# Final normalisation moved from the end of the kernel into the last eight passes

## The chip, the cores and the metric

The kernel runs on one core of a Trainium2 chip. The metric is the device time of one execution in microseconds (us), as the median of three runs. The engines named below are TensorE (PE, with its weight loads as PEld), VectorE (DVE), ScalarE (ACT), GpSimd (POOL) and SyncE (SP), which issues the DMAs.

## The reference, cut to what matters

The input is 16 sequences of 128 tokens with 128 features. Three blocks follow one another, each with a residual and a normalisation around it:

```python
x = _layernorm(x + _L0_attn_ref(x, ...))          # linear attention, one layer
x = _layernorm(x + _L0_xattn_ref(x, ctx_2048, ...))  # cross attention, one layer
x = _layernorm(x + _L0_ffn_ref(x, ...))           # six layers, below

def _L0_ffn_ref(x, ...):
    for i in range(DEPTH):                         # DEPTH = 6
        x = attn_layer(shift_tokens(x), ...) + x   # local attention, 16 heads of 64, windows of 32
        x = ffn_layer(shift_tokens(x), ...) + x    # layernorm, gated GELU of width 341
    return x

def _layernorm(x, axis=-1, eps=1e-05):
    m = jnp.mean(x, axis=axis, keepdims=True)
    v = jnp.var(x, axis=axis, keepdims=True)
    return (x - m) / jnp.sqrt(v + eps)
```

The change is about the last line of the three: the normalisation of x + ffn(x), over the features of each token, where x on the left is the input of the six layers and is kept until then. A token's result needs nothing of the other tokens, so a sequence (a batch) can be normalised as soon as its sixth layer is done.

## The kernel before

All activations stay in SBUF: tile x holds tokens on partitions and [batch, feature] along the free dimension, and tile ybuf, of the same shape, holds the kept input of the six layers (ACT copies it there, semaphore `kept`, before the passes begin).

The six layers are 48 passes, eight to a layer (PASSES, LPASS). A pass takes two batches (PAIR) in four quarters k = 0 to 3: each batch in two halves of eight heads, a "unit" each. The engines run the passes as a software pipeline. In quarter k PE projects unit k (`project_qka`, `project_qkb`, `project_v`, all through the helper `three`, lines L1601 to L1603), scores the unit of the quarter before, weighs the values of the unit two before and projects the output of the unit three before. The FFN of a pair runs two passes behind its attention: its statistics (`ff_stats`) stand at the end of k=3, its apply (`ff_apply`, L1065) in k=0 of the next pass, its matmuls in k=0 to k=2, and its residual (`residual_ff`, L1043) at the end of k=2. So the last layer's pairs get their final x in passes 42 to 49; passes 48 and 49 are the drain, in which no unit is projected.

`passes` sets this order for each engine: passes 0 and 1 unrolled, then loops (for engines with work between layers, one loop over five layers of eight passes and one of six passes, 42 to 47), then passes 48 and 49 unrolled. Every engine has its own `body(p)`, in which its instructions stand in a fixed order by quarter, and engines meet only through semaphores.

What DVE does in a quarter, in its own order: `rotate` (L988) the queries, sums of squares (L996), `rotate` the keys, sums, `weigh` (L1019, L1022), `row_max3` (L1005), `less_max3` (L1011), then the residuals (L1043 at k=2, `residual_wo` L1037) and at k=3 `ff_stats` (L1050, L1055, L1058). PE's `project_v` waits for the first rotation of its unit, because it writes the bank that this rotation reads. POOL adds the rotated halves (L708), scales them (L716), splits a weight chunk at k=2 (`split_wq`, L689), copies a half of x at k=3 (`first_half`, L730), and takes the power -0.5 of the variances (`rsqrt_of`, L660). SP issues eight DMAs per unit for the windows of the values (`windows`, L561), which wait for `u_v`, as well as loads of x (L540, L542), of lnz (`load_z`, L549) and of weights (`next_weights`, L579 and L491).

After the passes the final normalisation goes over four groups of four batches:

```python
            with dve.Fori(0, GROUPS) as g:
                xs = x[:, bass.ds(g * G, G), :]
                dve.wait_ge(ln_out, g + LN_FINAL)
                dve.tensor_tensor(lnz[:, :, :], xs, ybuf[:, bass.ds(g * G, G), :], ALU.add).then_inc(last_z, 1)
                dve.wait_ge(last_z, g + 1)
                norm(g + (LN_FINAL + 1), zg, xg(g), 1e-5)
```

`norm` takes four bn_stats (L790), four bn_aggr (L795), adds epsilon (L798), waits for POOL's power and applies mean and scale into x (L805). SP stores each group (L620).

Of the kernel before, what the change touches and what calls it, by code (L numbers as in the profile page):

```python
# [26 lines left out]
ALU = mybir.AluOpType  # L27
# [3 lines left out]
P = 128  # L31
B = 16
# [17 lines left out]
G = 4  # L50
GROUPS = B // G
# [9 lines left out]
PAIR = 2  # L61
PASSES = LAYERS * B // PAIR
LPASS = B // PAIR
# [37 lines left out]
def bound(v, hi):  # L101
    return v if isinstance(v, int) else v.with_bounds(min_val=0, max_val=hi)
# [35 lines left out]
def live_ff(t, back):  # L138
    return not isinstance(t, int) or 0 <= t - back < PASSES


def passes(eng, body, between=None):

    for t in range(2):
        body(t)
    if between is None:
        with eng.Fori(2, PASSES) as t:
            body(t)
    else:
        with eng.Fori(0, LAYERS - 1) as l:  # L150
            between(l)
            with eng.Fori(0, LPASS) as g:
                body(l * LPASS + (g + 2))
        between(LAYERS - 1)
        with eng.Fori(0, LPASS - 2) as g:
            body(g + ((LAYERS - 1) * LPASS + 2))
    for t in range(PASSES, PASSES + 2):
        body(t)


def build(nc, t, out):
    ctx = ExitStack()
    early = ExitStack()
    with ctx:
        def sb(name, shape, dt=F32):
            return ctx.enter_context(nc.sbuf_tensor(name, shape, dt))

        def sem(name):
            return ctx.enter_context(nc.semaphore(name))
# [20 lines left out]
        lns2 = sb("lns2", [P, D])  # L190
        lnb2 = sb("lnb2", [P, D])
        ybuf = sb("ybuf", [P, B, D])

        rot_cs = sb("rot_cs", [P, 2, 2, DH])
        qks_all = sb("qks_all", [P, LAYERS, 2, DH])
# [207 lines left out]
        post2 = sem("post2")  # L403
        kept = sem("kept")
        last_z = sem("last_z")
        tab_done = sem("tab_done")
        vec_done = sem("vec_done")
        wq_hi = sem("wq_hi")
# [50 lines left out]
        def _(sp):  # L459
# [123 lines left out]
                sp.sem_inc(sp_go, 1)  # L583
                load_wq(bound(p + (LPASS + 1), LPASS * (LAYERS + 1)))

            def body(p):
                for k in range(UPER):
                    at = Unit(p, k)
                    if live(p, k, 0):
                        windows(at)  # L590
                        if at.half == 1 and not (isinstance(p, int) and p >= PASSES - 1):
                            ahead(at, p)
                    if k == 1 and live_ff(p, 1):
                        load_z(Unit(p, -3), 0)
                    if k == 2 and live_ff(p, 1):
                        load_z(Unit(p, -1), 1)
                    if k == 3 and live(p, k, 0):
                        next_weights(p)

            def between(l):  # L600
                if not isinstance(l, int):
# [11 lines left out]
            for b in range(2):  # L613
                sp.wait_ge(x3_ps, b + 1)
                load_x(b + 2, b)
            passes(sp, body, between)
            ov = out.rearrange("b p d -> p b d")
            for g in range(GROUPS):
                sp.wait_ge(ln_out, LN_FINAL + g + 1)
                sp.dma_start(ov[:, g * G:(g + 1) * G, :], x[:, g * G:(g + 1) * G, :]).then_inc(st_out, 16)  # L620
            sp.wait_ge(ld_wq, 16 * (LPASS + 1 + PASSES))
            sp.wait_ge(ld_w1, 16 * LAYERS)
            sp.wait_ge(ld_wo, 16 * (1 + PASSES))
            sp.wait_ge(ld_w2, 16 * 3 * LAYERS)
            sp.wait_ge(st_out, 16 * GROUPS)


        @block.gpsimd
        def _(pool):
# [105 lines left out]
                pool.tensor_tensor(xfTl[:, :, :], xfT[:, :, :], xfTh[:, :, :].bitcast(F32), ALU.subtract  # L735
                                   ).then_inc(f_split, 1)

            def body(p):
                for k in range(UPER):
                    if k == 1 and live_ff(p, 2):  # L740
                        split_xf(Ff(p, 2))
                    at = Unit(p, k)
                    if live(p, k, 0):
                        add(at, 0, u_rota, u_sca, u_adda)
                        add(at, 1, u_rotb, u_scb, u_addb)
                    if k == 3 and live_ff(p, 1):
                        first_half(Ff(p, 1), Unit(p, -1))
                    if live(p, k, 0):
                        scale(at, 0, u_adda, u_ta_ps, u_sca)
                        scale(at, 1, u_addb, u_tb_ps, u_scb)  # L750
                        if at.half == 1:
                            xT_low(at.bpair, nx(at, 2))
                        if k == 2:
                            split_wq(p + LPASS, bound(((p >> 3) + 1) & 1, 1), bound(p % LPASS, LPASS - 1))
                    if k == 3 and live_ff(p, 1):
                        rsqrt_of(Ff(p, 1).n + LN_FF)

# [8 lines left out]
                                       ).then_inc(tab_done, 1)  # L766
            xT_low(0, 1)
            xT_low(1, 2)
            passes(pool, body, between)
            with pool.Fori(0, GROUPS) as n:  # L770
                rsqrt_of(n + (LN_FINAL + 1))


        @block.vector
        def _(dve):
# [297 lines left out]
                dve.scalar_tensor_tensor(hT[0:cn, j, :], FABG[j][0:cn, 0:PAIR * P], b1a[0:cn, j:j + 1],  # L1073
                                         hT[0:cn, j, :], ALU.add, ALU.mult).then_inc(f_h, 1)

            def body(p):
                for k in range(UPER):
                    if k == 2 and live(p, k, 3):
                        take_oT(Unit(p, k - 3))
                    if k == 2 and live_ff(p, 2):  # L1080
                        gated(Ff(p, 2), 0)
                        gated(Ff(p, 2), 1)
                    at = Unit(p, k)
                    if live(p, k, 0):
                        rotate(at, 0, QKB[at.half], u_sqa, u_adda, u_rota)
                    if k == 2 and live_ff(p, 2):
                        gated(Ff(p, 2), 2)
                    if live(p, k, 0):
                        dve.wait_ge(u_ssq, nu(at, 1))
                        square_sums(at, 0)  # L1090
                        rotate(at, 1, QKB[1 - at.half], u_sqb, u_addb, u_rotb)
                        square_sums(at, 1)
                    if k == 0 and live_ff(p, 2):
                        ff_apply(Ff(p, 2))
                    if live(p, k, 2):
                        weigh(Unit(p, k - 2))
                    if live(p, k, 1):
                        row_max3(Unit(p, k - 1))
                        less_max3(Unit(p, k - 1))
                    if k == 2 and live_ff(p, 2):  # L1100
                        if live(p, k, 3):
                            dve.wait_ge(u_y_ps, nu(Unit(p, k - 3)))
                        residual_ff(Ff(p, 2))
                    if live(p, k, 3):
                        residual_wo(Unit(p, k - 3))
                    if k == 3 and live_ff(p, 1):
                        ff_stats(Ff(p, 1))

            def between(l):

# [1 line left out]
                dve.wait_ge(vec_done, l + 1)  # L1112
                dve.sem_inc(dve_go, 1)

            passes(dve, body, between)
            dve.wait_ge(f_x, FCREDIT + PASSES)
            for slot in range(2):
                dve.wait_ge(ld_xin[slot], 32 * (LAYERS * B // 2 + 2))

            dve.wait_ge(kept, GROUPS)  # L1120
            with dve.Fori(0, GROUPS) as g:
                xs = x[:, bass.ds(g * G, G), :]
                dve.wait_ge(ln_out, g + LN_FINAL)
                dve.tensor_tensor(lnz[:, :, :], xs, ybuf[:, bass.ds(g * G, G), :], ALU.add).then_inc(last_z, 1)
                dve.wait_ge(last_z, g + 1)
                norm(g + (LN_FINAL + 1), zg, xg(g), 1e-5)


        @block.scalar
# [675 lines left out]
NVEC = 2 + 2 * FB  # L1805
LN_POST2 = 2 * GROUPS
LN_FF = 4 * GROUPS
LN_FINAL = LN_FF + PASSES

INPUTS = ["x", "ctx_2048", "L0_attn_gamma", "L0_attn_beta", "L0_attn_Wqkv", "L0_attn_Wout", "L0_xattn_Wq",  # L1810
          "L0_xattn_Wkv", "L0_xattn_null_kv", "L0_xattn_Wout", "L0_xattn_ln_scale", "L0_xattn_ln_bias",
# [60 lines left out]
```

## Time and profile before

| | |
|---|---|
| median of 3 runs | 2074.8 us (2073.15 to 2075.99) |
| profiled execution, its own time | 2077.68 us |
| its span, first to last instruction | 2075.6 us |
| TensorE's mean granted clock | 0.959 of full speed |
| busy | PE 91%, DVE 75%, ACT 70%, POOL 56% of the span |

The profile is of one execution. In the rows a time is counted from the span's start. "Busy" is an engine's share of the span; idle time on an engine that sets nothing costs nothing. A matmul's end is modelled, so busy times of PE are read by the stage and not by the instruction.

### The profile page before, as it was taken

How to read it: one execution, taken by the hardware profiler on the slowest of the kernel's cores; microseconds unless marked ns; L12 is line 12 of the kernel's file. 1: busy time of each engine (PE TensorE's matmuls, PEld its weight loads, DVE VectorE, ACT ScalarE, POOL GpSimd, SP SyncE). 2: the span in 40 equal slices, each digit the busy share in tenths (PEclk: the TensorE clock that was granted, in tenths of full speed). 3: DMA queues.
4: the chain of work that ended last, by engine and by line, in shares of the span. 5: the costliest groups of instructions: out<-in, count | busy, mean ns of one | idle time of the engine just before them, and what ended most of it. 6: DMA issues, size and time to landing. Idle time of an engine off the chain costs nothing.

```text
span 2075.6 us, 94754 instructions
## 1 busy us (share of the span) xinstructions
PE 1894.7 (91%) x35512; PEld 1559.6 (75%) x35512; DVE 1562.9 (75%) x3105; ACT 1442.9 (70%) x3337; POOL 1166.1 (56%) x1208
## 2 busy tenths in 40 slices
PE   5599999468999999999999999999999999999993
PEld 3488888346787878888787887778787887878872
DVE  4444444666888888888888888888888888888883
ACT  1155555355787878788787877878877887877871
POOL 1011111365667676766767676676767667676661
PEclk7699999769999999999999999999999999999996
DMA  4000000022222222222232222322223222222220
GB/s 128 3 6 5 3 5 5 19 54 75 68 76 66 74 76 73 71 69 74 70 78 73 69 74 69 80 69 73 72 67 82 69 71 73 71 70 69 75 68 26
DMA packets 178533, 125.43 MB, mean 60 GB/s; under 512 B 67413, under 2 KB 177214, under 8 KB 178238
## 3 DMA queue, kind: packets, MB, share of 16 engines
q1 hardware_dynamic: 178494, 124.93, 23.4%
q8 instruction: 22, 0.36, 0.1%
q14 instruction: 17, 0.14, 0.0%
HBM read 24.66 MB, written 1.05 MB: 12 GB/s over the span
## 4 chain that ended last, share of the span: by engine, by line
PE 60%; DVE 16%; issue 13%; ACT 4%; POOL 1%; DVEq 1%; DMA 0%; ACTq 0%; POOLq 0%; SPq 0%
PE psum L1601 6%; PE psum L1689 6%; PE psum L1603 5%; DVE rt L988 5%; PE psum L1602 5%; PE psum L1626 4%; PE psum L1672 4%; PE psum L1680 4%; PE psum L1648 4%; PE psum L1720 4%; DVE lnx L1065 3%; PE psum L1552 3%; PE psum L1559 2%; PE psum L1659 2%; DVE ssq L996 2%
## 5 line engine op out<-in xcount | busy, mean ns | idle before, releaser
L708 POOL TENSOR_TENSOR ra<-rt 128x512 f32<-128x512 f32 x384 | 492.5, 1283 | 433.1 <-DVE rt L988 433.0
L988 DVE TENSOR_TENSOR rt<-psum,rot_tab 128x1024 f32<-128x1024 f32 x384 | 468.2, 1219 | 135.5 <-ACT sq L1279 135.5
L716 POOL TENSOR_TENSOR qks<-ra,rn 128x512 f32<-128x512 f32 x384 | 392.9, 1045 | 69.3 <-ACT rn L1320 64.4
L1601 PE MATMUL psum<-wh,xTh 128*128 (+1 forms) x576 | 281.0, 488 | 3.0 <-DVE rt L988 0.8
L996 DVE TENSOR_REDUCE ssq<-sq 128x8 f32<-128x512 f32 x384 | 259.2, 675 | 0.0
L1279 ACT ACTIVATE sq<-psum 128x512 f32<-128x512 f32 x384 | 230.0, 599 | 27.1 <-PE psum L1603 21.7
L1626 PE MATMUL psum<-ident,qks 128*128 128x128 f32 x1536 | 237.7, 278 | 0.8 <-POOL qks L716 0.6
L1284 ACT ACTIVATE qkT<-psum 128x512 f32<-128x512 f32 x384 | 231.6, 603 | 2.5 <-PE psum L1626 2.3
L1603 PE MATMUL psum<-wh,xTl 128*128 (+1 forms) x576 | 229.8, 399 | 0.0
L1689 PE MATMUL psum<-wo,oT 128*128 (+1 forms) x1536 | 220.4, 287 | 8.4 <-issue 2.7
L1602 PE MATMUL psum<-wl,xTh 128*128 (+1 forms) x576 | 227.5, 395 | 0.0
L1689 PEld LDWEIGHTS psum<-wo,oT 128*128 128x128 f32 x1536 | 188.9, 193 | 27.7 <-issue 22.9
L1626 PEld LDWEIGHTS psum<-ident,qks 128*128 128x128 f32 x1536 | 173.5, 141 | 13.7 <-POOL qks L716 1.5
L1672 PEld LDWEIGHTS psum<-vw,pT 64*32 64x32 f32 x12288 | 139.9, 105 | 58.2 <-issue 57.7
L1672 PE MATMUL psum<-vw,pT 64*32 64x65 f32 x12288 | 171.7, 225 | 1.2 <-ACT pT L1296 1.2
L1648 PE MATMUL psum<-qkT 64*32 64x64 f32 (+1 forms) x12288 | 163.4, 220 | 8.0 <-issue 8.0
L1325 ACT ACTIVATE pr<-pr 128x512 f32<-128x512 f32 x192 | 120.2, 626 | 58.2 <-DVE pr L1011 58.2
L1290 ACT ACTIVATE oT<-psum 128x512 f32<-128x512 f32 x144 | 86.0, 597 | 88.8 <-PE psum L1680 88.8
L670 POOL TENSOR_TENSOR pr<-pr,rden 128x312 f32<-128x312 f32 x64 | 45.3, 707 | 181.3 <-DVE rden L915 181.3
L1648 PEld LDWEIGHTS psum<-qkT 64*32 64x32 f32 x12288 | 137.0, 104 | 9.3 <-issue 9.1
L660 POOL TENSOR_TENSOR lnrs<-lnvar,half 128x4 f32<-128x4 f32 x68 | 70.2, 1033 | 127.9 <-DVE lnvar L798 117.2
L1301 ACT ACTIVATE v<-psum 128x512 f32<-128x512 f32 x192 | 115.0, 599 | 34.0 <-PE psum L1603 34.0
(159 smaller groups left out, 4140.7 us busy)
## 6 DMA issues: line engine op xcount, KB each, us to landing
vw<-v SPq DMA_DIRECT2D x1152, 65.0 KB, 2.0
vw<-v SPq DMA_DIRECT2D x384, 32.5 KB, 1.8
wst<-in_w_qkv_chunks SPq DMA_DIRECT2D x57, 192.0 KB, 2.3
xin<-x SPq DMA_DIRECT2D x100, 32.0 KB
xin<-x SPq DMA_DIRECT2D x100, 31.8 KB
wo<-in_w_o_chunks SPq DMA_DIRECT2D x48, 64.0 KB, 2.4
lnz<-x SPq DMA_DIRECT2D x96, 31.8 KB
wkv<-in_L_xattn_Wkv SPq DMA_DIRECT2D x1, 2048.0 KB, 10.3
```

The lines of the kernel that those rows point to most:

```text
L708: pool.tensor_tensor(halves(ra[:, ab, :]), halves(rt[:, ab, 0, :]), halves(rt[:, ab, 1, :])[:, :, ::-1, :], ALU.add).then_inc(add_done, 1)
L716: pool.tensor_tensor(qks[:, ab, :].rearrange("p (g d) -> p g d", d=DH), ra[:, ab, :].rearrange("p (g d) -> p g d", d=DH), rn[:, ab, :].uns ...
L988: dve.tensor_tensor(rt[:, ab, :, :].rearrange("p c (a h d) -> p c a h d", h=HQ, d=DH), qk_bank.rearrange("p (a h d) -> p a h d", h=HQ, d=D ...
L996: ins = dve.tensor_reduce(ssq[:, ab, :], sq[:, ab, :].rearrange("p (g d) -> p g d", d=DH), AX.X, ALU.add)
L1284: act.activation(qkT[:, ab, :, :], TB_.rearrange("p (j t) -> p j t", t=P), ACT.Copy).then_inc(qkT_done, 1)
L1601: pe.matmul(ps, xh, whi, start=True, stop=False)
L1602: pe.matmul(ps, xh, wlo, start=False, stop=False)
L1603: return pe.matmul(ps, xl, whi, start=False, stop=True)
L1626: mm = pe.transpose(TB_[:, j * P:(j + 1) * P], qks[:, ab, j * P:(j + 1) * P], ident[:, :])
L1648: mm = pe.matmul(S3[w * WINDOW:(w + 1) * WINDOW, e, r, lo * WINDOW:2 * WINDOW], qkT[d, r // 2, r % 2, w * WINDOW:(w + 1) * WINDOW], qkT[d, ...
L1672: mm = pe.matmul(O3[w * WINDOW:(w + 1) * WINDOW, e, r, :], pT[j, 0, r, w * WINDOW:(w + 1) * WINDOW], vw[j, at.half, w, r, :], start=True, ...
L1689: mm = pe.matmul(TB_[:, 0:D], oT[:, 0, j, :], wo[:, at_batch(at.slot, 1), j, :].rearrange("p o n -> p (o n)"), start=(r == 0), stop=(r == ...
```

## The change

In the last eight passes (42 to 49) every engine that takes part runs a body with an ending. DVE adds the kept rows to the pair's final x, two batches, and takes statistics and variance at the end of k=2 (`last_sum`); POOL takes the power at the end of its k=2; DVE applies mean and scale at the end of k=3 (`last_apply`), into ybuf, whose kept rows of that pair are no longer needed; SP stores the pair from ybuf at the end of its k=3. The intermediate sum lies in the second half of lnz, and four small tiles hold the statistics. The loop over four groups, its powers on POOL and its stores on SP are gone. DVE's wait on `kept` moves ahead of the passes. PE's and ACT's programs stay as they are.

```diff
@@ def passes(eng, body, between=None, ending=None):
+    body = body if ending is None else ending
+    if between is not None or ending is not None:
         with eng.Fori(0, LPASS - 2) as g:
             body(g + ((LAYERS - 1) * LPASS + 2))
     for t in range(PASSES, PASSES + 2):
@@ sync
+                    if k == 3 and ending:
+                        store(Ff(p, 2))
...
+            def store(ff):
+
+                sp.wait_ge(last_out, ff.n - (PASSES - LPASS))
+                sp.sem_inc(sp_go, 1)
+                sp.dma_start(ov[:, at_batch(ff.batch, PAIR), :], ybuf[:, at_batch(ff.batch, PAIR), :]).then_inc(st_out, 16)
...
-            for g in range(GROUPS):
-                sp.wait_ge(ln_out, LN_FINAL + g + 1)
-                sp.dma_start(ov[:, g * G:(g + 1) * G, :], x[:, g * G:(g + 1) * G, :]).then_inc(st_out, 16)
@@ gpsimd
+                    if k == 2 and ending:
+                        pool.wait_ge(last_var, Ff(p, 2).n - (PASSES - LPASS))
+                        pool.tensor_tensor(frs[:, :], fvar[:, :], half[:, 0:PAIR], ALU.pow).then_inc(last_rs, 1)
...
-            with pool.Fori(0, GROUPS) as n:
-                rsqrt_of(n + (LN_FINAL + 1))
@@ vector
+            def last_sum(ff):
+
+                n = ff.n - (PASSES - LPASS)
+                dve.wait_ge(f_x, ff.n + FCREDIT)
+                dve.sem_inc(dve_go, 1)
+                one = lnz[:, PAIR:2 * PAIR, :]
+                dve.tensor_tensor(one, x[:, at_batch(ff.batch, PAIR), :], ybuf[:, at_batch(ff.batch, PAIR), :], ALU.add
+                                  ).then_inc(last_z, 1)
+                dve.wait_ge(last_z, n)
+                dve.sem_inc(dve_go, 1)
+                for j in range(PAIR):
+                    ins = dve.bn_stats(fstat[:, j, :], lnz[:, PAIR + j, :])
+                ins.then_inc(last_stats, 1)
+                dve.wait_ge(last_stats, n)
+                dve.sem_inc(dve_go, 1)
+                for j in range(PAIR):
+                    ins = dve.bn_aggr(fmv[:, j, :], fstat[:, j, :])
+                ins.then_inc(last_mv, 1)
+                dve.wait_ge(last_mv, n)
+                dve.tensor_scalar(fvar[:, :].unsqueeze(2), fmv[:, :, 1:2], lneps[:, 0:1], None, ALU.add
+                                  ).then_inc(last_var, 1)
+
+            def last_apply(ff):
+
+                dve.wait_ge(last_rs, ff.n - (PASSES - LPASS))
+                for j in range(PAIR):
+                    b = bound(ff.batch + j, B - 1)
+                    ins = dve.tensor_scalar(ybuf[:, at_batch(b, 1), :].rearrange("p o d -> p (o d)"),
+                                            lnz[:, PAIR + j, :], fmv[:, j, 0:1], frs[:, j:j + 1],
+                                            ALU.subtract, ALU.mult)
+                ins.then_inc(last_out, 1)
...
+                    if k == 2 and ending:
+                        last_sum(Ff(p, 2))
+                    if k == 3 and ending:
+                        last_apply(Ff(p, 2))
...
+            dve.wait_ge(kept, GROUPS)
+            passes(dve, body, between, ending)
...
-            dve.wait_ge(kept, GROUPS)
-            with dve.Fori(0, GROUPS) as g:
-                xs = x[:, bass.ds(g * G, G), :]
-                dve.wait_ge(ln_out, g + LN_FINAL)
-                dve.tensor_tensor(lnz[:, :, :], xs, ybuf[:, bass.ds(g * G, G), :], ALU.add).then_inc(last_z, 1)
-                dve.wait_ge(last_z, g + 1)
-                norm(g + (LN_FINAL + 1), zg, xg(g), 1e-5)
```

## Rows read from the trace of the kernel before

**Rows 1.** Windows, pass 45: us; busy PE, PEld, DVE, ACT, POOL; clock; DMA; GB/s.

```profile
1944.40:1977.00 32.60, 32.14 (x688) 26.36 (x687) 27.80 (x48) 26.11 (x55) 22.16 (x23) 1.00 0.28 71
```

**Rows 2.** Timeline of the kernel's end: start us, us, engine, line, what.

```profile
2053.41 0.42 DVE L1043 TENSOR_TENSOR x<-x,psum 128x256 f32<-128x256 f32 x1 [1.70 <-PE psum L1720]
2054.20 0.69 DVE L1124 TENSOR_TENSOR lnz<-x,ybuf 128x512 f32 x1 [0.36 <-DVE x L1043]
...
2058.88 0.69 DVE L1124 TENSOR_TENSOR lnz<-x,ybuf 128x512 f32 x1 [0.17 <-DVE x L805]
...
2071.66 1.11 DVE L805 TENSOR_SCALAR x<-lnz,lnmv,lnrs 128x128 f32 x4 [1.12 <-POOL lnrs L660]
```

**Rows 3.** Timeline of the first drain pass, 48, and its last FFN statistics.

```profile
2040.89 0.49 DVE L1050 BATCH_NORM_STATS2 lnstat<-lnz 128x6 f32<-128x128 f32 x2 [3.54 <-DMA lnz<-x]
2041.53 0.25 DVE L1055 BATCH_NORM_AGGREGATE lnmv<-lnstat 128x2 f32<-128x6 f32 x2 [0.15 <-DVE lnstat L1050]
2041.81 0.23 DVE L1058 TENSOR_SCALAR lnvar<-lnmv,lneps 128x4 f32<-128x4 f32 x1
2042.12 1.01 POOL L660 TENSOR_TENSOR lnrs<-lnvar,half 128x4 f32<-128x4 f32 x1 [4.42 <-DVE lnvar L1058]
2043.17 0.60 DVE L1065 TENSOR_SCALAR lnx<-lnz,lnmv,lnrs 128x128 f32<-128x128 f32 x2 [1.12 <-POOL lnrs L660]
```

**Rows 4.** Timeline of DVE alone, end of k=2 of pass 45 to k=0.

```profile
1944.78 0.28 DVE L1037 TENSOR_TENSOR x<-x,psum 128x128 f32 x1
1946.03 1.22 DVE L988 TENSOR_TENSOR rt<-psum,rot_tab 128x1024 f32<-128x1024 f32 x1 [0.97 <-ACT sq L1279]
...
1951.84 0.48 DVE L1050 BATCH_NORM_STATS2 lnstat<-lnz 128x6 f32<-128x128 f32 x2
1952.75 0.41 DVE L1058 TENSOR_SCALAR lnvar<-lnmv,lneps 128x4 f32<-128x4 f32 x1
1953.56 1.23 DVE L988 TENSOR_TENSOR rt<-psum,rot_tab 128x1024 f32<-128x1024 f32 x1 [0.40 <-ACT sq L1279]
...
1957.02 1.18 DVE L1065 TENSOR_SCALAR lnx<-lnz,lnmv,lnrs 128x128 f32<-128x128 f32 x2
```

**Rows 5.** Timeline of POOL alone around the same stretch.

```profile
1943.26 2.04 POOL L716 TENSOR_TENSOR qks<-ra,rn 128x512 f32<-128x512 f32 x2 [0.65 <-ACT rn L1320]
1945.27 1.02 POOL L689 TENSOR_TENSOR wl<-wst,wh 128x384 f32 x1
```

**Rows 6.** Timeline of earlier stages: DVE and POOL side by side.

```profile
394.39 1.01 POOL L660 TENSOR_TENSOR lnrs<-lnvar,half 128x4 f32<-128x4 f32 x1 [3.84 <-DVE lnvar L798]
394.50 0.69 DVE L961 TENSOR_TENSOR lnz<-lnx,x 128x512 f32<-128x512 f32 x1 [0.19 <-issue]
...
398.57 0.68 DVE L952 TENSOR_TENSOR lnx<-lnx,lns 128x512 f32<-128x512 f32 x1
398.74 1.39 POOL L660 TENSOR_TENSOR lnrs<-lnvar,half 128x4 f32<-128x4 f32 x1 [2.39 <-DVE lnvar L798]
...
423.55 0.99 POOL L689 TENSOR_TENSOR wl<-wst,wh 128x384 f32 x1
423.61 1.00 DVE L805 TENSOR_SCALAR x<-lnz,lnmv,lnrs 128x128 f32<-128x128 f32 x1 [1.12 <-POOL lnrs L660]
...
424.50 0.86 POOL L765 TENSOR_TENSOR rot_tab<-rot_cs,qks_all 128x128 f32<-128x128 f32 x2
```

**Rows 7.** Timeline of PE's weight loads: first load of project_v at k=3, 0, 2.

```profile
1947.44 0.19 PEld L1601 LDWEIGHTS psum<-wh,xTh 128*128 128x128 f32 x1
...
1954.92 0.19 PEld L1601 LDWEIGHTS psum<-wh,xTh 128*128 128x128 f32 x1 [0.18 <-issue]
...
1971.84 0.19 PEld L1601 LDWEIGHTS psum<-wh,xTh 128*128 128x128 f32 x1 [0.22 <-DVE rt L988]
```

**Rows 8.** Timeline of SP's issues and their reader on PE, passes 45 and 46.

```profile
1958.79 10.83 SPq L561 DMA_DIRECT2D vw<-v  x16
...
1972.74 0.86 PE L1672 MATMUL psum<-vw,pT 64*32 64x65 f32 x64
```

More of the change, by code:

```diff
@@ L139, in live_ff, with passes @@
     return not isinstance(t, int) or 0 <= t - back < PASSES
-def passes(eng, body, between=None):
+def passes(eng, body, between=None, ending=None):
     for t in range(2):
         body(t)
-    if between is None:
+    if between is None and ending is None:
         with eng.Fori(2, PASSES) as t:
+            body(t)
+    elif between is None:
+        with eng.Fori(2, PASSES - LPASS + 2) as t:
             body(t)
@@ L192, in build @@
         ybuf = sb("ybuf", [P, B, D])
+        fstat = sb("fstat", [P, PAIR, 6])
+        fmv = sb("fmv", [P, PAIR, 2])
+        fvar = sb("fvar", [P, PAIR])
+        frs = sb("frs", [P, PAIR])
         rot_cs = sb("rot_cs", [P, 2, 2, DH])
@@ L405, in build @@
         last_z = sem("last_z")
+        last_stats = sem("last_stats")
+        last_mv = sem("last_mv")
+        last_var = sem("last_var")
+        last_rs = sem("last_rs")
+        last_out = sem("last_out")
         tab_done = sem("tab_done")
@@ L584, in next_weights, with body @@
                 load_wq(bound(p + (LPASS + 1), LPASS * (LAYERS + 1)))
-            def body(p):
+            def body(p, ending=False):
                 for k in range(UPER):
@@ L615, in _, with ending @@
                 load_x(b + 2, b)
-            passes(sp, body, between)
+            def store(ff):
+                sp.wait_ge(last_out, ff.n - (PASSES - LPASS))
+                sp.sem_inc(sp_go, 1)
+                sp.dma_start(ov[:, at_batch(ff.batch, PAIR), :], ybuf[:, at_batch(ff.batch, PAIR), :]).then_inc(st_out, 16)
+            def ending(p):
+                body(p, True)
             ov = out.rearrange("b p d -> p b d")
-            for g in range(GROUPS):
-                sp.wait_ge(ln_out, LN_FINAL + g + 1)
-                sp.dma_start(ov[:, g * G:(g + 1) * G, :], x[:, g * G:(g + 1) * G, :]).then_inc(st_out, 16)
+            passes(sp, body, between, ending)
             sp.wait_ge(ld_wq, 16 * (LPASS + 1 + PASSES))
@@ L624, in _ @@
             sp.wait_ge(ld_w2, 16 * 3 * LAYERS)
-            sp.wait_ge(st_out, 16 * GROUPS)
+            sp.wait_ge(st_out, 16 * LPASS)
         @block.gpsimd
@@ L736, in split_xf, with body @@
                                    ).then_inc(f_split, 1)
-            def body(p):
+            def body(p, ending=False):
                 for k in range(UPER):
@@ L768, in _, with ending @@
             xT_low(1, 2)
-            passes(pool, body, between)
-            with pool.Fori(0, GROUPS) as n:
-                rsqrt_of(n + (LN_FINAL + 1))
+            def ending(p):
+                body(p, True)
+            passes(pool, body, between, ending)
         @block.vector
@@ L1074, in gated, with body @@
                                          hT[0:cn, j, :], ALU.add, ALU.mult).then_inc(f_h, 1)
-            def body(p):
+            def last_sum(ff):
[26 more added lines that the diff above has]
+                ins.then_inc(last_out, 1)
+            def body(p, ending=False):
                 for k in range(UPER):
@@ L1113, in between, with ending @@
                 dve.sem_inc(dve_go, 1)
-            passes(dve, body, between)
+            def ending(p):
+                body(p, True)
+            dve.wait_ge(kept, GROUPS)
+            passes(dve, body, between, ending)
             dve.wait_ge(f_x, FCREDIT + PASSES)
@@ L1807 @@
 LN_FF = 4 * GROUPS
-LN_FINAL = LN_FF + PASSES
 INPUTS = ["x", "ctx_2048", "L0_attn_gamma", "L0_attn_beta", "L0_attn_Wqkv", "L0_attn_Wout", "L0_xattn_Wq",
```

## The prediction

> **What bounds the kernel now.** I read the page's busy line first (in the table above): TensorE leads with 91% of the span. The windows by pass then give the stage this change enters: a pass of the last layer lasts 32.60 us, PE busy 32.14 and DVE 27.80 of it [rows 1]. So PE sets a pass's length and DVE has some 4.8 us to spare, and the question is where that spare time lies. The timeline of the end shows the second stage, in which PE does nothing: the last residual of the FFN (L1043) ends at 2053.83, and then four groups go one after the other through add, statistics, POOL's power and apply, each 4.68 us after the one before (2054.20 to 2058.88), each waiting 1.12 us for POOL. The last apply ends at 2072.77, and the span ends 2.83 us later, behind the last store [rows 2].
>
> **What the new tail costs.** Six pairs (passes 42 to 47) and, in the first drain pass, a seventh are normalised earlier; after pass 49's residual only one pair is left. From the end of L1043: 0.37 to the add (as now), 0.42 for 128x256 (L1043 has that shape and time), a gap of 0.14, two bn_stats 0.48, 0.14, two bn_aggr 0.25, 0.04, the variance 0.23, 0.08 to POOL, the power 1.01, 0.04, two applies 0.60 (the DVE and POOL durations and gaps of the first drain pass [rows 3]). That is 3.80; with 2.83 for the store, 6.63 us. The power has half as many columns and the store half the bytes, but I keep both at the full price; they could be only shorter. Now it is 2075.60 - 2053.83 = 21.77. **Gain 15.14 us.**
>
> **What goes into each pass.** `last_sum` stands at the end of DVE's quarter k=2 and `last_apply` at the end of k=3, so what counts is DVE's idle time directly behind each. Behind k=2 DVE idles 0.97 us before the rotation (L988) of k=3; behind k=3, 0.40 before that of the next k=0 [rows 4]. In between it runs without a break for 7.1 us. So of the 4.8 us spare, only 0.97 + 0.40 can take the new work.
>
> `last_sum`: its wait on f_x is met, since L1037 runs after L1043. From L1037's end at 1945.06: add 0.42, 0.14, statistics 0.48, 0.14, aggregates 0.25, 0.04, variance 0.23, 0.03 to the rotation, and 0.04 to start: 1.77. To this I add a hold. The add reads two tiles in SBUF while POOL is in the middle of its scale (L716, until 1945.30), with split_wq (L689) queued right behind [rows 5]. How the two disturb each other is shown elsewhere: POOL's power beside the two-tile multiply L952 took 1.39 instead of 1.01, and DVE's first apply beside split_wq lasted 1.00, to that instruction's end, and ended at 424.61 although POOL's next one had begun at 424.50 [rows 6]. So the add waits until about 1945.32, 0.22 later. Sum 1.99; less 0.97, the rotation of k=3 comes 1.02 us late. Without a hold 0.80; held behind split_wq as well (1.02), 2.04.
>
> Does PE wait for that rotation? project_v of k=3 loads its weights at 1947.44, and the rotation ended at 1947.25; project_v of k=0 loads at 1954.92 after a rotation that ended at 1954.79, with 0.18 idle before; that of k=2 is released by it outright [rows 4, 7]. From end to load takes up to 0.13, so k=3 has about 0.1 us of cover and k=0 none. PE loses 1.02 - 0.1 = 0.9 at k=3, and what PE loses it doesn't get back, as it is busy 32.14 of 32.60.
>
> The same rule is in the Trainium skill, GPSIMD Engine Reference, Key points: GpSimd shares its SBUF interfaces with VectorE and contends with its instructions that read two SBUF tiles or use both ports. It speaks against this change, for by it every add, variance and apply that falls beside a long POOL instruction is held. The rows agree, and by the rule taken at its worst the sum would be that of the fourth case below.
>
> `last_apply`: POOL's power for it starts when the variance is done, about 1947.1, and ends before POOL's next add may start (the rotation must end first, at 1948.3), so POOL loses nothing and the apply needn't wait. The two applies cost 0.60 alone and 1.18 beside a POOL instruction [rows 3, 4]. Beside them POOL runs the FFN's power; beside such a power the two-tile add L961 took its usual 0.69 [rows 6], so I take 0.60 and keep 1.18 as the bound. Less the 0.40 idle, plus the 0.1 of cover that PE used up: 0.3 more at k=0, where PE has no cover.
>
> So a pass costs 0.9 + 0.3. k=3 is paid six times (5 x 0.9 and 1.0 in pass 47, where PE waits for DVE's pr outright), k=0 five times, since the first drain pass has no projections: 5.5 + 1.5 = **7.0 us**.
>
> **Queues and the drain.** SP comes to the store behind next_weights and ahead of the windows of k=0, which start at 1958.79; the apply ends near 1955, so SP doesn't wait there. The sixteen issues of those windows and of k=1's go back to back for 10.83 us, 0.68 each, so the store costs the first eight about one such issue. They then end near 1964.9 instead of 1964.2, land at most 2.83 later (the time of the last store with all that follows it), and their reader, weighted_v3, comes at 1972.74: 5 us of cover [rows 2, 8]. With that gone, PE would wait for the windows. Moved ahead of the passes is the wait on `kept`; DVE's first work there waits for ACT, whose copies come first in its own order: nothing. In drain pass 48 POOL's new power stands before its copy for the next statistics (L730, 128x128, which would then end near 2040.6), but these wait until 2040.89 for a DMA anyway: hidden by 0.3 [rows 3]. There, however, the applies start just ahead of the FFN's power, which is on the path (DVE waits 1.12 for it), and hold it as L952 did: **0.35**, between 0 and 0.4 [rows 3, 6].
>
> **Sum.** -15.14 + 7.0 + 0.35 = -7.8 us. The profiled execution took 2077.68 (span 2075.60 and 2.08 around it), so 2069.9 for such a one; it lies 2.9 above the median of the runs, 2074.8, from which I forecast **2067.0 us**.
>
> **Rivals.**
> 1. The forecast, bounds of its own: without the hold (6 x 0.22 less) 2065.7; with the applies at 1.18 in each pass (5 x 0.58 more) 2069.9. Chance 0.60.
> 2. All hidden: PE makes the time up, because its waits on k=0, k=2 and on "issue" move rather than add. Only 0.35 is paid: 2074.8 - 14.8 = 2060.0. For it speaks DVE's spare 4.8 us; against it, that the loads of project_v at three of four quarters follow their rotation within 0.2 us [rows 7]. 0.14.
> 3. POOL wins at the boundary and the add waits for split_wq too: 1.02 a pass more, 6.1 in all: 2073.1, within measurement of before. For it: POOL's L689 starts the moment L716 ends. Against it: DVE got in between POOL's queued instructions in [rows 6]. 0.18.
> 4. Slower: the shared reads, at their worst. Add held for a full split_wq (+0.80 on the 0.22), variance held 0.18 (0.41 against 0.23 [rows 3, 4]), each apply at the 1.00 of the held first one [rows 6] instead of 0.30 (+1.4), and POOL in turn held by DVE so that its scale, and the transposes behind it, are late by another instruction (1.0). That is 3.4 a pass on the 1.2: 6 x 4.6 = 27.6 against 14.8, so 2087.6. It decides once a pass costs more than 14.8 / 6 = 2.5. Against it: the statistics L1050 take 0.48 in a pass, with POOL at work, and 0.49 in the drain without [rows 3, 4]. 0.08.
>
> **Range and chances.** What tells from no change here is about 0.2%, 4.1 us. From 2060.0 (case 2) to 2073.1 (case 3) leaves out case 4 and edges, under 2 in 10; the forecast's own range is 2065.7 to 2069.9. Faster: cases 1 and 2 and a little of 3: 0.76. Within 0.2%: most of 3: 0.16. Slower: 0.08.
>
> **What would show it.** In the profile after: one add of 128x256 per pass in the last eight; passes 42 to 47 at 33.5 to 34.0 us instead of 32.60; before k=3's rotation no idle time; project_v of k=3 and k=0 waiting for DVE; some 6.6 us from the last residual to the span's end; the windows later, but no wait for them. I am wrong if the passes stay at 32.6 (case 2), if the new add lasts over 1 us (cases 3 and 4), or if the applies wait for POOL's power.

## The result and the profile after

| | median of the runs | beside it, the kernel before | ratio |
|---|---|---|---|
| after, first comparison | 2064.83 us (2060.89 to 2066.31, 6 runs) | 2073.98 (2070.18 to 2075.99, 6 runs) | 0.9957 [0.9946, 0.9969] |
| after, second comparison | 2062.17 (2054.88 to 2069.33, 6 runs) | 2075.69 (2071.01 to 2078.62, 11 runs) | 0.9929 [0.9911, 0.9947] |

The kernel is 9 to 14 us faster; 2067.0 had been forecast, between 2060.0 and 2073.1. The profiled execution of after took 2060.89, its span is 2058.74, 16.9 shorter than that of before.

**The end.** Timeline of the kernel's end, after: start us, us, engine, line, what, and in brackets the idle time before it and who ended it.

```profile
2052.63 0.42 DVE L1071 TENSOR_TENSOR x<-x,psum 128x256 f32<-128x256 f32 x1 [1.70 <-PE psum L1780]
2053.20 0.42 DVE L1110 TENSOR_TENSOR lnz<-x,ybuf 128x256 f32<-128x256 f32 x1
...
2054.68 0.23 DVE L1123 TENSOR_SCALAR fvar<-fmv,lneps 128x2 f32<-128x2 f32 x1
2054.99 0.70 POOL L781 TENSOR_TENSOR frs<-fvar,half 128x2 f32<-128x2 f32 x1 [9.27 <-DVE fvar L1123]
2055.72 0.60 DVE L1131 TENSOR_SCALAR ybuf<-lnz,fmv,frs 128x128 f32<-128x128 f32 x2 [0.81 <-POOL frs L781]
2056.41 0.39 SPq L638 DMA_DIRECT2D out_y<-ybuf  x1
```

Against [rows 2]: one pair is left behind the last residual (L1071, ends 2053.05), and the span ends 5.69 us behind it, where it was 21.77. The end gives 16.08 us.

**A pass.** Windows of pass 45 from residual to residual, after, with the columns of [rows 1].

```profile
1942.58:1976.24 33.66, 32.33 (x690) 26.33 (x687) 29.71 (x56) 26.26 (x55) 23.11 (x24) 1.00 0.30 73
```

The pass is 1.06 us longer than in [rows 1], while PE is busy nearly as before: it waits. The five intervals between the residuals of passes 42 to 47 are 33.77, 33.60, 33.66, 33.66 and 33.67, together 168.36 where before has 163.06: 5.30 us. Where PE waits is seen in DVE's timeline and in the first weight loads of `project_v`; first DVE, with POOL's behind it:

```profile
1942.92 0.28 DVE L1065 TENSOR_TENSOR x<-x,psum 128x128 f32 x1
1943.22 0.54 DVE L1110 TENSOR_TENSOR lnz<-x,ybuf 128x256 f32 x1
1943.92 0.49 DVE L1115 BATCH_NORM_STATS2 fstat<-lnz 128x6 f32<-128x128 f32 x2 [0.15 <-DVE lnz L1110]
...
1944.84 0.23 DVE L1123 TENSOR_SCALAR fvar<-fmv,lneps 128x2 f32<-128x2 f32 x1
1945.02 1.23 DVE L1016 TENSOR_TENSOR rt<-psum,rot_tab 128x1024 f32<-128x1024 f32 x1
...
1951.74 0.40 DVE L1086 TENSOR_SCALAR lnvar<-lnmv,lneps 128x4 f32<-128x4 f32 x1
1952.06 0.59 DVE L1131 TENSOR_SCALAR ybuf<-lnz,fmv,frs 128x128 f32 x2
1952.80 1.22 DVE L1016 TENSOR_TENSOR rt<-psum,rot_tab 128x1024 f32<-128x1024 f32 x1 [0.15 <-issue]
...
1941.44 2.05 POOL L740 TENSOR_TENSOR qks<-ra,rn 128x512 f32<-128x512 f32 x2 [0.65 <-ACT rn L1380]
1943.44 1.20 POOL L713 TENSOR_TENSOR wl<-wst,wh 128x384 f32 x1
1945.15 0.71 POOL L781 TENSOR_TENSOR frs<-fvar,half 128x2 f32<-128x2 f32 x1 [0.51 <-DVE fvar L1123]
```

And PE's weight loads of `project_v`, after, at k=3, k=0 and k=2:

```profile
1946.29 0.19 PEld L1661 LDWEIGHTS psum<-wh,xTh 128*128 128x128 f32 x1 [0.67 <-DVE rt L1016]
...
1954.16 0.19 PEld L1661 LDWEIGHTS psum<-wh,xTh 128*128 128x128 f32 x1 [0.59 <-issue]
...
1971.04 0.19 PEld L1661 LDWEIGHTS psum<-wh,xTh 128*128 128x128 f32 x1 [0.16 <-DVE rt L1016]
```

Behind the residual (ends 1943.20) the rotation of k=3 now begins 1.82 us later, where [rows 4] had 0.97 of idle time and nothing else: 0.85 late. Of this PE loses 0.67, where [rows 7] shows no idle time. At k=0 it loses 0.59 where it lost 0.18: 0.41 more. (The profile names no releaser there; but in both kernels, in each of passes 42 to 46, the load comes 0.13 to 0.14 behind the rotation's end, so it is the rotation that it waits for.) 0.67 + 0.41 is the 1.06 of the windows, to 0.02.

**The drain.** Timeline of pass 48, after, with the FFN's statistics and the power as in [rows 3]:

```profile
2040.21 0.49 DVE L1078 BATCH_NORM_STATS2 lnstat<-lnz 128x6 f32<-128x128 f32 x2 [1.86 <-DMA lnz<-x]
...
2041.27 0.60 DVE L1131 TENSOR_SCALAR ybuf<-lnz,fmv,frs 128x128 f32<-128x128 f32 x2
...
2041.44 1.03 POOL L684 TENSOR_TENSOR lnrs<-lnvar,half 128x4 f32<-128x4 f32 x1 [2.07 <-DVE lnvar L1086]
```

The applies run beside POOL's power, and it takes 1.03 us, against 1.01.

**What the profile shows besides.** In pass 47 `project_v` of k=3 waits 0.68 for DVE (PE's load, after):

```profile
2013.62 0.19 PEld L1661 LDWEIGHTS psum<-wh,xTh 128*128 128x128 f32 x1 [0.68 <-DVE rt L1016]
```

So the change accounts for -16.08 at the end, 5.30 in five passes, 0.68 in pass 47 and 0.02 for the power in the drain: -10.1 us. The two profiled spans differ by 16.9. Of the rest, 5.2 lies ahead of the first pass's residual, which comes at 524.32 instead of 529.49, and some 1.7 in the drain, which is 42.72 long instead of 43.72 in spite of the 0.68. Both go with TensorE's granted clock, the third number from the end of a row of windows. In the drain, between the same two waits of PE in pass 48, before and then after:

```profile
2024.61:2034.22 9.61, 6.72 (x98) 6.14 (x99) 3.05 (x7) 3.30 (x5) 0.00 (x0) 0.82 0.05 15
```

```profile
2025.49:2033.54 8.05, 5.16 (x98) 4.61 (x99) 3.05 (x7) 3.30 (x5) 0.00 (x0) 1.00 0.11 32
```

The same work of PE takes 1.56 less busy time, and the stretch is 1.56 shorter: that is most of the 1.7. Windows of an early stretch, before and then after:

```profile
400.00:450.00 50.00, 15.16 (x105) 9.50 (x106) 31.57 (x93) 15.05 (x32) 26.45 (x34) 0.54 0.16 41
```

```profile
400.00:450.00 50.00, 17.80 (x248) 12.05 (x249) 32.45 (x85) 18.25 (x40) 28.03 (x36) 0.61 0.18 45
```

0.54 is close to the lower of the clock's levels (1.2 GHz) for the whole stretch, 0.61 spends more of it at the upper one (2.4 GHz), in code that the change doesn't touch. In this stretch PE is busy 15 to 18 us of 50; in the passes the granted clock is 1.00. Whether the early gain belongs to the change is what the first two runs ask.

### The profile page after: what moved, and what is told of

It reads as the page before. It is cut to its first block, busy times and chain, and to the rows that moved or that the text cites. A ratio compares the mean times of both kernels' runs of the same rounds, so it can differ in the third digit from the quotient of the medians.

```text
span 2058.7 us, 94810 instructions
## 1 busy us (share of the span) xinstructions
PE 1888.3 (92%) x35512; PEld 1552.7 (75%) x35512; DVE 1565.0 (76%) x3109; ACT 1444.8 (70%) x3337; POOL 1169.2 (57%) x1212
## 4 chain that ended last, share of the span: by engine, by line
PE 61%; DVE 16%; issue 12%; ACT 3%; POOL 1%; DVEq 1%; DMA 0%; ACTq 0%; POOLq 0%; SPq 0%
PE psum L1661 7%; PE psum L1663 6%; PE psum L1749 6%; PE psum L1662 6%; DVE rt L1016 5%; PE psum L1686 5%; PE psum L1732 4%; PE psum L1708 4%; PE psum L1740 4%; PE psum L1780 4%; DVE lnx L1093 3%; PE psum L1612 3%; PE psum L1619 2%; DVE ssq L1024 2%; PE psum L1719 2%
## 5 line engine op out<-in xcount | busy, mean ns | idle before, releaser
L740 POOL TENSOR_TENSOR qks<-ra,rn 128x512 f32<-128x512 f32 x384 | 393.0, 1045 | 69.0 <-ACT rn L1380 64.2
L1661 PEld LDWEIGHTS psum<-wh,xTh 128*128 128x128 f32 x576 | 109.8, 191 | 41.7 <-issue 21.0
```

Source lines behind the costliest of these rows:

```text
L740: pool.tensor_tensor(qks[:, ab, :].rearrange("p (g d) -> p g d", d=DH), ra[:, ab, :].rearrange("p (g d) -> p g d", d=DH), rn[:, ab, :].uns ...
L1661: pe.matmul(ps, xh, whi, start=True, stop=False)
```

## The experiments

Per pass, below, means the interval between two FFN residuals among passes 42 to 47. "Before" and "after" are the two kernels.

**1 and 2. Both kernels again.** No edit.

> The changed kernel once more, to part what belongs to the change from what differs between executions. Theory A (place): the change is worth +1.06 us in each of the five whole passes 42 to 46 (33.65 instead of 32.60), nothing certain in the drain, and -16.1 behind the last residual, so 9 to 11 us under the kernel before in the median; the profile shows 33.6 to 33.7 per pass again. The 5.2 us by which the first residual of the FFN came earlier in the first profile (524.3 against 529.5) belongs to the granted clock of that execution and does not repeat. Rival B: the earlier start belongs to the change (the moved wait on the kept rows), then it repeats, and the median is 14 to 17 us under.

> The kernel before, profiled a second time. Theory A: passes of 32.60 us again, 22.2 us from the last residual's start to the span's end; the first residual anywhere between 523 and 531 and the first drain pass at 26 or 27 us, as the granted clock falls out. Rival B: the first residual stands at 529 to 530 again and the drain pass at 27.0, which would make both a gain of the change.

After: 2062.17 us, ratio 0.9929 [0.9911, 0.9947]; its passes take 33.74, 33.65, 33.66, 33.67 and 33.67, and the span ends 5.71 behind the last residual, but the first residual comes at 529.89. Before: 2075.99, passes 32.6, first residual at 527.24. So the price of the pass and the gain at the end repeat to a tenth, and the early gain doesn't. The drain doesn't repeat either: 44.88 long, at a granted clock of 0.97 in pass 48 and 0.50 in pass 49, where the first profile of after has 42.72 at 1.00 and 0.69, and both of before have 43.72 at 0.94 and 0.69.

Over the twelve executions profiled here the first residual lies from 519.2 to 529.9, and at the extremes the granted clock from 400 to 450 us goes with it: 0.68 at 519.2 and 0.53 at 529.9. Early stretch and drain are left out of what follows, which reads passes and the end from the profiles and takes times as a second witness. One thing stays open: the medians of experiments 3, 4, 9 and 10 and of after in this comparison lie 3.4 to 6.2 us further below before than passes, pass 47 and the end account for, those of the first comparison and of experiment 8 do not. Whether the change has a share in the clock of the other stretches, two profiles of before are too few to tell.

**3. Only the last two pairs.** The loop over passes 42 to 47 runs the body without an ending; only passes 48 and 49 normalise and store their pairs. The other 12 batches are neither normalised nor stored.

```diff
+    plain = body
     body = body if ending is None else ending
...
         with eng.Fori(0, LPASS - 2) as g:
-            body(g + ((LAYERS - 1) * LPASS + 2))
+            plain(g + ((LAYERS - 1) * LPASS + 2))
```

> Left out: the first six pairs (12 of 16 batches) are neither normalised nor stored; passes 42 to 47 run as in the kernel before, passes 48 and 49 as in the changed one. Theory A (PE pays for DVE's lateness in passes 42 to 47): passes of 32.60 us, and the median some 6.2 us under the changed kernel (5 x 1.06 and 0.9 in pass 47), 15 to 16 under the kernel before. Rival C (the added work in the passes is hidden and the longer passes have another cause): the same time as the changed kernel within 1 us.

Measured 2055.08 (2051.24 to 2058.99, 5 runs), ratio 0.991 [0.9896, 0.9925], 7.1 below after on the same chip (6.2 expected) and 20.6 below before (15 to 16 expected; its profile has the early first residual of 519.2). The passes are back at 32.58 to 32.65, and so are, at k=0, DVE's idle time ahead of the rotation and PE's wait (DVE's timeline, then PE's loads, of this kernel):

```profile
1944.09 1.23 DVE L1017 TENSOR_TENSOR rt<-psum,rot_tab 128x1024 f32<-128x1024 f32 x1 [0.41 <-ACT sq L1340]
```

```profile
1945.45 0.19 PEld L1662 LDWEIGHTS psum<-wh,xTh 128*128 128x128 f32 x1 [0.18 <-issue]
```

The whole price of a pass comes from the work added to passes 42 to 47, and the end's gain doesn't need it. It doesn't say yet whether the work or its place has the price.

**4. The same work, spread out.** Everything is computed. Only the add stays at the end of k=2; statistics and variance go to the end of the next pass's k=1, POOL's power to the start of its k=2, one apply to either side of the FFN's residual in that k=2, the store one pass later. The core of the edit, on DVE:

```diff
+                    if k == 2 and ending in ('rest', 'last'):
+                        last_apply(Ff(p, 3), [0])
                     if k == 2 and live_ff(p, 2):
...
                         residual_ff(Ff(p, 2))
...
+                    if k == 1 and ending in ('rest', 'last'):
+                        last_stat(Ff(p, 3))
+                    if k == 2 and ending in ('rest', 'last'):
+                        last_apply(Ff(p, 3), [1])
+                    if k == 2 and ending in ('rest', 'last'):
+                        dve.wait_ge(last_out, Ff(p, 3).n - (PASSES - LPASS))
                     if k == 2 and ending:
                         last_sum(Ff(p, 2))
```

> All of the work, in other places of DVE's order: only the add stays at the end of k=2; statistics and variance move to the end of the next pass's k=1, where DVE idles 1.8 us, the power to the start of POOL's k=2, the two applies around that pass's FFN residual, where DVE idles 0.4 and 0.97; the store comes one pass later. The last pair is done as in the changed kernel. Theory A (place): what counts is the idle time behind each piece; passes of 32.6 to 32.9 us, and 4 to 6 us under the changed kernel. Rival D (load: DVE's total work, or the reads shared with POOL, set the price wherever the work stands): passes of 33.4 us or more, and the same time as the changed kernel within 1.5 us.

Measured 2058.55 (2054.3 to 2060.47, 6 runs), ratio 0.9914 [0.99, 0.9928], 3.6 below after's median on the same chip. A pass takes 33.0 (the first, without applies, 32.72), a little more than the 32.6 to 32.9 expected and less than the 33.4 of rival D. The same instructions in other places cost 0.4 instead of 1.06: the price is mainly one of place. What is left shows in DVE's timeline of this kernel, with POOL's split behind it:

```profile
1943.38 0.76 DVE L1123 TENSOR_TENSOR lnz<-x,ybuf 128x256 f32 x1 [0.41 <-DVE ybuf L1148]
1944.07 1.21 DVE L1029 TENSOR_TENSOR rt<-psum,rot_tab 128x1024 f32<-128x1024 f32 x1
...
1942.85 1.01 POOL L720 TENSOR_TENSOR wl<-wst,wh 128x384 f32 x1
```

The add waits 0.41 for the second apply and so begins in the middle of split_wq, and it ends only when that has ended (1943.86).

**5. No applies.** As after, but in passes 42 to 47 DVE leaves out the two applies (those pairs are stored without mean and scale). Its wait for the power and the signal to the store stay.

```diff
                     if k == 3 and ending:
-                        last_apply(Ff(p, 2))
+                        if isinstance(p, int):
+                            last_apply(Ff(p, 2))
+                        else:
+                            dve.wait_ge(last_rs, Ff(p, 2).n - (PASSES - LPASS))
+                            dve.sem_inc(last_out, 1)
```

> Left out: in passes 42 to 47 the two applies of mean and scale (12 of 16 batches are stored as they were kept); sum, statistics, power and store stay. Theory A: the price of k=0 goes (PE idle before project_v of k=0 back from 0.59 to 0.18), that of k=3 stays (0.67): passes of 33.2 to 33.3 us instead of 33.65. Rival D (price by DVE's total work): the applies are 0.6 of 2.4 us of new work, so a quarter of 1.06 goes, 33.4.

Measured once, 2064.5 us; the passes take 33.37 to 33.63, 33.5 in the mean. PE's loads of this kernel, k=3 and k=0:

```profile
1950.45 0.19 PEld L1665 LDWEIGHTS psum<-wh,xTh 128*128 128x128 f32 x1 [0.66 <-DVE rt L1016]
...
1958.14 0.19 PEld L1665 LDWEIGHTS psum<-wh,xTh 128*128 128x128 f32 x1 [0.37 <-issue]
```

The wait at k=3 stays; that at k=0 falls to 0.37 in this pass and to 0.43 or 0.44 in the other four. In the mean of the five it is 0.42, against 0.61 in after and 0.18 in before. So leaving out the applies gives back 0.19 of the 0.43, and the passes miss both expectations (33.2 to 33.3, and 33.4 for the rival). The section on the prediction shows what the rest is.

**6. The add twice.** As after, with a second, useless add of the same two tiles into another buffer beside the first.

```diff
                 one = lnz[:, PAIR:2 * PAIR, :]
+                dve.tensor_tensor(lnx[:, PAIR:2 * PAIR, :], x[:, at_batch(ff.batch, PAIR), :],
+                                  ybuf[:, at_batch(ff.batch, PAIR), :], ALU.add)
```

> The add of kept rows and residual is done twice in each of the last eight passes (the second copy goes into an unused part of another tile). Theory A: the slack at the end of k=2 is used up, so all of the second add (0.35 to 0.45 us) goes to PE: passes of 34.0 to 34.15 us. Rival C (PE's loss has another cause than DVE's lateness): 33.65 as with one add.

Measured once, 2067.93 us. The passes take 34.8, 1.14 more than after's and well above what was expected of 0.42 us of work (34.0 to 34.15). DVE's timeline of this kernel, POOL's split, and PE's load at k=3:

```profile
1946.77 0.52 DVE L1110 TENSOR_TENSOR lnx<-x,ybuf 128x256 f32 x1
1947.21 1.23 DVE L1112 TENSOR_TENSOR lnz<-x,ybuf 128x256 f32 x1
...
1946.96 1.19 POOL L713 TENSOR_TENSOR wl<-wst,wh 128x384 f32 x1
```

```profile
1950.97 0.19 PEld L1663 LDWEIGHTS psum<-wh,xTh 128*128 128x128 f32 x1 [1.79 <-DVE rt L1016]
```

The second add begins behind split_wq, lasts 1.23 and ends 0.29 after it. The expectation failed because it took the add at the time that it has alone. A wait of DVE reaches PE one for one: 1.12 more at k=3.

**7. No split.** As after, but POOL leaves out split_wq in passes 42 to 47, where its result serves no further layer.

```diff
-                        if k == 2:
+                        if k == 2 and ending:
+                            pool.wait_ge(wq_hi, p + (LPASS + 1))
+                            pool.sem_inc(wq_split, 1)
+                        elif k == 2:
```

> Left out: in passes 42 to 47 POOL does not split the weight chunk (the chunks are those of a layer that does not exist, nothing reads them); its semaphore counts on. Theory A with reads shared between DVE and POOL: the add, now 0.54 to 0.55 us, lasts 0.42 again or is held by the scale alone, and passes shorten by at most 0.13, to 33.5 to 33.65. Rival D (shared reads set most of the price): passes of 33.2 us or less.

Measured once, 2063.41 us; the passes stay at 33.66 (33.60 to 33.69). The add, from DVE's timeline of this kernel:

```profile
1946.39 0.51 DVE L1113 TENSOR_TENSOR lnz<-x,ybuf 128x256 f32 x1
```

It is still held, by the scale (L740, which ended at 1946.63), and not by the split. In after it goes first and the split is the one that waits: 1.20 instead of 1.02.

**8. One store.** As after, with one DMA of the whole of ybuf at the end in place of eight in the passes.

```diff
-                    if k == 3 and ending:
-                        store(Ff(p, 2))
...
+            sp.wait_ge(last_out, LPASS)
+            sp.dma_start(ov[:, :, :], ybuf[:, :, :]).then_inc(st_out, 16)
```

> The stores of the eight pairs are replaced by one store of all sixteen batches behind the last apply. Theory A (SP and the DMA queues have cover): passes stay at 33.65 us, and the time grows by what a 1 MB store takes longer than a 128 KB one at the very end, 2 to 5 us over the changed kernel. Rival E (the stores disturb the passes): passes shorten by 0.2 us or more and make up part of it.

Measured 2066.54 (2065.34 to 2067.31, 6 runs), ratio 0.9966 [0.9953, 0.9978]. The passes are 33.66 as with the stores, so these cost nothing there; the span ends 8.90 behind the last residual instead of 5.69, so the single store costs 3.2.

**9. Spread, and no split.** Experiments 4 and 7 together; everything is computed.

> The spread order again, and besides POOL leaves out split_wq in the last eight passes, where what it makes is no longer used. In the spread order the add lasts 0.76 us, beginning 0.53 us after split_wq began and ending with it, and PE still lost 0.4 us a pass against the kernel before. Theory that the rest of the price is this hold: the add lasts 0.42 to 0.45, the rotation of k=3 comes 0.3 earlier, PE's wait of 0.30 there goes, and passes 43 to 47 take 32.65 to 32.8 us instead of 33.0, together about 1.0 to 1.5 us off the time of the spread order (2058.5), so about 2057. Rival, that the rest is the 0.41 us wait of the add for the applies, or other places: the passes stay at 32.95 to 33.05 and the time is the same.

Measured 2057.26 (2054.85 to 2059.73, 5 runs), ratio 0.9908 [0.9893, 0.9922] to before on its own chip. The passes take 32.65 to 32.74, 163.45 for the five against 168.36 of after and 163.06 of before. DVE's timeline and PE's loads at k=3 and k=0 of this kernel:

```profile
1942.63 0.45 DVE L1151 TENSOR_SCALAR ybuf<-lnz,fmv,frs 128x128 f32 x1
1943.49 0.42 DVE L1126 TENSOR_TENSOR lnz<-x,ybuf 128x256 f32 x1 [0.41 <-DVE ybuf L1151]
1943.83 1.22 DVE L1032 TENSOR_TENSOR rt<-psum,rot_tab 128x1024 f32<-128x1024 f32 x1
```

```profile
1945.12 0.19 PEld L1693 LDWEIGHTS psum<-wh,xTh 128*128 128x128 f32 x1
...
1952.69 0.19 PEld L1693 LDWEIGHTS psum<-wh,xTh 128*128 128x128 f32 x1 [0.27 <-issue]
```

The add takes the 0.42 that it has alone, the wait at k=3 is gone, and what is left, 0.08 a pass, is at k=0 (0.27 instead of 0.18). The 0.41 of waiting for the apply is still there and can cost no more than this 0.08.

**10. Both applies ahead of the residual.** As 9, but neither apply stands behind the FFN's residual.

```diff
-                        last_apply(Ff(p, 3), [0])
+                        last_apply(Ff(p, 3))
...
-                    if k == 2 and ending in ('rest', 'last'):
-                        last_apply(Ff(p, 3), [1])
```

> As the spread order without split_wq, and both applies stand ahead of the FFN's residual, so that the add finds them done and begins at once behind residual_wo. Theory that the wait of 0.41 us ahead of the add is part of the rest of the price: the wait goes, the residual begins 0.2 to 0.45 later, which nothing waits for soon, the add ends 0.3 to 0.4 earlier than in the run with the applies on both sides, and passes 43 to 47 take 32.6 to 32.7 us; the time about 2056 to 2057. Rival, that a late residual costs PE as much as the wait did (the output projection of the next unit waits for it): the passes are the same as, or up to 0.3 us longer than, those with the applies on both sides.

Measured 2058.18 (2051.39 to 2062.63, 6 runs), ratio 0.9909 [0.989, 0.9927]: by the times alone, which spread over 11 us, no different from 9. The passes are: 33.26 to 33.27 (the first 33.62), 0.6 longer, where 32.6 to 32.7 had been expected. DVE's timeline of this kernel, POOL's scale, and the matmul of PE that waits:

```profile
1942.57 1.46 DVE L1151 TENSOR_SCALAR ybuf<-lnz,fmv,frs 128x128 f32 x2
1943.95 0.41 DVE L1087 TENSOR_TENSOR x<-x,psum 128x256 f32 x1
...
1941.90 2.05 POOL L747 TENSOR_TENSOR qks<-ra,rn 128x512 f32<-128x512 f32 x2 [0.66 <-ACT rn L1410]
```

```profile
1944.80 0.63 PE L1716 MATMUL psum<-ident,qks 128*128 128x128 f32 x4 [0.58 <-DVE x L1081]
```

Two applies back to back beside the scale take 1.46 instead of 0.60: each is held by one of the scale's two instructions (0.46 and 1.08 instead of 0.34) and ends 0.08 behind it. So the residuals come late and PE's transposes wait 0.58 for the second of them. The rival named for this run (a late residual costs PE as much) holds, at 0.6 a pass instead of its 0.3 at most, and what makes the residual late is the hold of the applies.

## Why the prediction was right, and where it was not

**The end.** Forecast 6.63 us, measured 5.69. The gap before the add is 0.15 and not 0.37, POOL's power on two columns 0.70 and not 1.01, and what follows the last apply 2.42 and not 2.83: together 0.94. The last two were kept at full price knowingly.

**The place.** That only the idle time directly behind each piece of work counts, and not DVE's 4.8 us of spare, is what experiments 3, 4 and 9 bear out: the same work costs 1.06 a pass in one order, 0.4 in another, and 0.08 there without split_wq, whose removal alone changed nothing (experiment 7). With that, rival 2 (all hidden) was wrong for this order, though it describes what another order reaches.

**k=3.** The step was right, its size too large: 0.9 forecast, 0.67 measured, and 0.68 instead of 1.0 in pass 47. The rotation is 0.85 late and not 1.02; 0.10 of the difference is the hold on the add (0.12, not 0.22). PE's cover, the lateness that costs it nothing, is 0.18 and not 0.1: the forecast let a load come 0.13 behind the rotation that releases it, and here it comes 0.04 behind (1946.29 after 1946.25), which makes 0.15 of the 0.18. The mechanism of the hold was right, but a held add ends sooner after POOL's instruction than a whole add takes (below).

**k=0.** 0.3 forecast, 0.41 measured here, 0.43 in the mean of the five passes. Both its terms were right in kind and too small. Counted from PE's first projection of k=0, these are the rows of before and of after:

```profile
1951.60 0.50 PE L1601 MATMUL psum<-wh,xTh 128*128 x1
```

```profile
1950.42 0.49 PE L1661 MATMUL psum<-wh,xTh 128*128 x1
```

DVE's variance (L1058, L1086) ends 1.56 behind it before and 1.72 after, so 0.16 of the cover that k=3 used up is carried on to here (0.1 forecast). From there to the rotation it is 0.40 before and 0.66 with the applies between, 0.26 more (0.2 forecast); the applies do last 0.59, as taken. Together the rotation is 0.42 late. Experiment 4 shows that lateness is carried on although DVE has idle time ahead of this rotation, for it adds nothing at the end of k=3:

```profile
1949.45 0.49 PE L1690 MATMUL psum<-wh,xTh 128*128 x1
...
1950.79 0.40 DVE L1099 TENSOR_SCALAR lnvar<-lnmv,lneps 128x4 f32<-128x4 f32 x1
1951.56 1.23 DVE L1029 TENSOR_TENSOR rt<-psum,rot_tab 128x1024 f32<-128x1024 f32 x1 [0.38 <-issue]
...
1952.92 0.19 PEld L1690 LDWEIGHTS psum<-wh,xTh 128*128 128x128 f32 x1 [0.33 <-issue]
```

The variance ends 1.74 behind PE's projection, the idle time stays at 0.38, and PE waits 0.15 longer than before. The same carry, and 0.08 more behind the variance, where the wait and the signal were left in, make up the 0.24 that experiment 5 didn't get back. So not all of the 0.40 of idle time in [rows 4] could take lateness.

**The drain's hold.** This step failed. The applies were to hold the FFN's power in pass 48 by 0.35, as L952 had held one in [rows 6]. The power took 1.03: it is not held by these applies. An apply reads one tile and L952 reads two; no run tests whether that is the reason.

**Rivals 3 and 4.** Their mechanism is real, and it is missed by 0.22 us: in after the add begins at 1943.22 and the split would begin at 1943.44. Experiment 6 shows what happens behind that edge: an add held for 0.81, where rival 3 has 1.02 for the whole of split_wq. Experiment 10 shows the held applies of rival 4. In the order of the change the add comes first.

**Queues.** The store stands ahead of the windows as forecast, and these bring no wait (SP's queue and PE, after; compare [rows 8]):

```profile
1957.44 0.43 SPq L638 DMA_DIRECT2D out_y<-ybuf  x1
1958.53 10.34 SPq L577 DMA_DIRECT2D vw<-v  x16
...
1971.93 0.86 PE L1732 MATMUL psum<-vw,pT 64*32 64x65 f32 x64
```

Their issues end 3.06 ahead of PE's matmul on them, where it was 3.12. That matmul shows no idle time ahead of it, and experiment 8 finds no price.

**The sum.** -10.1 from the profile against -7.8: 0.94 at the end, 0.7 in five passes, 0.3 in pass 47, 0.33 in the drain. The four err to the same side; only within a pass do two errors partly cancel, k=3 by 0.23 too dear and k=0 by 0.11 too cheap. Both medians lie under the bounds that case 1 set itself (2065.7 to 2069.9). The medians' differences, -9.2 and -13.5, lie around -10.1, and further apart than the passes and the end of the profiles differ; what varies is the early stretch and the drain.

## What to carry to other kernels

Here work moved into a busy loop cost what it exceeded of the idle time directly behind it, whatever the engine had spare in the whole: cut such work into pieces and give each to its own gap. Check each time that the gap's end is what another engine waits for, and that the gap shrinks when the work ahead of it comes late, as the 0.40 ahead of k=0's rotation did not in experiment 4. When DVE and POOL both work in SBUF, compare the start times of DVE's instruction and of the long POOL instruction beside it: whether the add began 0.2 us before split_wq or 0.2 us after decided here whether it lasted 0.1 us longer than alone or 0.8. When runs of one kernel scatter by more than the effect, compare the stretches that were changed, pass by pass, and not the spans.

## What the runs showed of the hardware

An add of DVE that reads two tiles in SBUF and begins while POOL's scale or split runs ends just behind that instruction's end. Four adds of 128x256, alone 0.42:

| kernel | add begins | POOL's instruction ends | add ends | it lasts |
|---|---|---|---|---|
| after | 1943.22 | 1943.49 (scale) | 1943.76 | 0.54 |
| no split | 1946.39 | 1946.63 (scale) | 1946.90 | 0.51 |
| spread | 1943.38 | 1943.86 (split) | 1944.14 | 0.76 |
| add twice, the second | 1947.21 | 1948.15 (split) | 1948.44 | 1.23 |

Each ends 0.27 to 0.29 behind POOL, however long it had waited. The applies of experiment 10, one tile each, end 0.08 behind. The Trainium skill, Trainium Architecture — The Big Picture, section What this means for kernel authors, says that the port pair which VectorE and GpSimd share is an exclusive lock and no split of bandwidth. These rows agree: the hold grows with what is left of the other's instruction (0.12 to 0.81 us) and isn't a slower rate. It works the other way as well: split_wq took 1.20 behind an add that had begun ahead of it, and 1.02 in [rows 5].

POOL's power is another matter. It took 0.70 on two columns where it takes 1.01 on four, and the applies beside it kept their 0.60, in the passes and in the drain, though the second of them began after the power (in the drain 0.08 after it). [rows 6] has both: the two-tile add L961 beside a power kept its 0.69, and a power that began behind the two-tile multiply L952 took 1.39.
